# Routed feed-forward on one core: chosen rows moved by indirect DMA instead of one-hot matmuls

**Trace summary.** How to read it: one execution, slowest core, us unless ns; L and a number is a source line. 1 busy time by engine, 2 the same in 40 slices (tenths; PEclk the granted TensorE clock), 3 DMA queues, 4 the chain that set the end, 5 groups by cost and what they waited for, 6 DMA issues and landing times. The chain is left out here.

```text
span 899.1 us, 14253 instructions
## 1 busy us (share of the span) xinstructions
PE 732.8 (82%) x4632; PEld 651.4 (72%) x4632; DVE 679.5 (76%) x1558; ACT 516.1 (57%) x956; POOL 363.2 (40%) x242
## 2 busy tenths in 40 slices
PE   3998899637849999978989999989536756999996
PEld 2787788526739999976767787778435646999996
DVE  5588997787775778757459999999788686676653
ACT  5443344146764656555778988878425764656643
POOL 2734322077433353312156543353328633443320
PEclk9999999868979999998999999999757886999999
DMA  9101000000020000000000000000000001000101
GB/s 348 68 1 52 0 0 1 0 1 0 1 82 1 1 0 0 1 1 1 1 0 1 1 1 0 0 0 1 1 0 1 1 22 61 26 24 23 47 24 48
DMA packets 8638, 18.98 MB, mean 21 GB/s; under 512 B 768, under 2 KB 5376, under 8 KB 7952
## 3 DMA queue, kind: packets, MB, share of 16 engines
q1 hardware_dynamic: 8448, 18.39, 5.8%
q10 hardware_dynamic: 144, 0.02, 0.0%
HBM read 14.17 MB, written 4.23 MB: 20 GB/s over the span
## 5 line engine op out<-in xcount | busy, mean ns | idle before, releaser
L1276 ACT ACTIVATE h_gh<-h_hid,g_vec 128x256 fp32r<-128x256 f32 x128 | 60.9, 476 | 98.8 <-PE h_hid L83 98.7
L1339 DVE TENSOR_TENSOR h_gl<-h_hid,h_gh 128x512 fp32r<-128x512 f32 x64 | 43.8, 687 | 65.9 <-ACT h_hid L1277 64.8
L83 PE MATMUL h_yg<-g_w_h,h_gh 128*128 128x256 f32 x256 | 75.4, 295 | 7.3 <-DVE h_gl L1339 6.8
L969 DVE SCALAR_TENSOR_TENSOR l_junk<-l_exp,l_u,l_kth 8x512 f32<-8x512 f32 x100 | 73.8, 738 | 4.6 <-ACT l_exp L895 1.3
L1856 POOL TENSOR_TENSOR h_si<-h_si,h_xc 128x512 f32<-128x512 f32 x21 | 35.9, 1733 | 98.9 <-ACT h_si L1654 98.9
L83 PE MATMUL h_hid<-h_yg_h,g_w_h 128*128 128x256 f32 x256 | 71.5, 279 | 1.3 <-DVE h_yg_l L1331 1.3
L83 PE MATMUL h_yg<-g_w_l,h_gh 128*128 128x256 f32 x256 | 72.1, 282 | 0.0
L83 PE MATMUL h_yg<-g_w_h,h_gl 128*128 128x256 f32 x256 | 72.0, 281 | 0.0
L83 PE MATMUL h_hid<-h_yg_l,g_w_h 128*128 128x256 f32 x256 | 71.2, 278 | 0.0
L83 PE MATMUL h_hid<-h_yg_h,g_w_l 128*128 128x256 f32 x256 | 71.1, 278 | 0.0
L1733 DVE SCALAR_TENSOR_TENSOR h_xc<-k_light,g_vec,h_xc 128x512 f32<-128x512 f32 x72 | 65.4, 972 | 1.8 <-ACT h_xc L1644 1.0
(11 more groups left out here) (315 smaller groups left out, 2617.2 us busy)
## 6 DMA issues: line engine op xcount, KB each, us to landing
k_keys<-key_rows SPq DMA_DIRECT2D x14, 256.0 KB, 4.5
out<-g_x SPq DMA_DIRECT2D x7, 512.0 KB, 2.9
g_x<-in_x SPq DMA_DIRECT2D x2, 1536.0 KB, 11.9
raw_ff<-in_w SPq DMA_DIRECT2D x2, 1152.0 KB, 16.9
raw_ff<-in_gw SPq DMA_DIRECT2D x1, 1152.0 KB, 5.2
g_x<-in_x SPq DMA_DIRECT2D x2, 512.0 KB, 5.2
raw_qkv<-in_qkv SPq DMA_DIRECT2D x1, 768.0 KB, 5.6
raw_ff<-in_iw SPq DMA_DIRECT2D x1, 768.0 KB, 4.3
```

What stands on the lines that cost most here:

```text
L83: mm = nc.tensor.matmul(out, st, mv, start=first and n == 0, stop=last and n == len(flat) - 1, skip_group_check=True)
L969: nc.vector.scalar_tensor_tensor(w.junk[:, :], exps, u, w.kth[:, :], ALU.min, ALU.mult, accum_out=w.u[:, (j + 1) % 2:(j + 1) % 2 + 1]).the ...
L1276: nc.scalar.activation(w.gh[:, p % 2, u % 2, :], whole, ACT.Gelu, bias=g.b1[:, u:u + 1])
L1339: nc.vector.tensor_tensor(w.gl[:, p % 2, :, :], hid[p % 2][:, :].rearrange("p (u s) -> p u s", u=2), w.gh[:, p % 2, :, :].bitcast(F32), AL ...
```

**Old kernel.**

| | us |
|---|---|
| time, median of 3 runs (899.8 to 904.22) | 902.72 |
| the profiled execution's own time | 900.87 |
| its span | 899.1 |
| busy: TensorE matmul | 732.8 (82%) |
| busy: TensorE weight load | 651.4 (72%) |
| busy: VectorE | 679.5 (76%) |
| busy: ScalarE | 516.1 (57%) |
| busy: GpSimd | 363.2 (40%) |

**Computes.**

```python
x = x + attn_a(layernorm(x))
x = x + ffn(layernorm(x))
x = x + hawk(layernorm(x))          # the gated recurrence
x = x + ffn(layernorm(x))
# ffn(x), per batch of 512 tokens:
light_out = ffn_light(x)                                    # every token, hidden 128
sel_scores, sel_idx = coor_descent_route(x, token, 256)     # 50 iterations over 512 scores, then top 256
routed = x[batch_range, sel_idx]
routed_out = ffn_heavy(routed) * sel_scores[..., None]      # 256 chosen tokens, hidden 1024
heavy_out = zeros_like(x).at[batch_range, sel_idx].set(routed_out)
return light_out + heavy_out
```

**Patch.** Each light batch's normed rows are also written to a DRAM tensor of 4,096 rows, `tokens`. Instead of a one-hot matrix, TensorE spreads the ranks along the free axis, and VectorE finds for each of the 256 slots the number of its token. GpSimd gathers the chosen rows by indirect DMA, and TensorE transposes them. The heavy output is copied out of PSUM by ScalarE (the bias comes in by a matmul), scattered to `tokens` by indirect DMA, loaded back as 512 rows by SyncE and added to `x` by VectorE. Batches 0 and 1 are ranked and gathered at the end of the light part. The hidden units of the heavy part have four banks and the accumulator two, and the last two down products of a batch stand in the next batch's body. In the light part the low half of every batch's rows comes from TensorE and ScalarE, where before VectorE made every other one, and the light loop goes by single batches.

```diff
+def spread_ranks(nc, pe, f, b, to, s, g, kept):
+    n = B * f + b
+    pe.wait_ge(s.b_rank, RANK * (n + 1) - 1)
+    pe.wait_ge(s.b_num, IDX_STEPS * n)
+    for t in range(T):
+        mm = nc.tensor.transpose(to[:, t * P:(t + 1) * P], kept.rank[:, t:t + 1].broadcast_to([P, P]), g.ident[:, :])
+    mm.then_inc(s.b_rr, 1)
...
-def one_hot(nc, v, f, b, one, s, kept):
-    for t in range(T):
-        nc.vector.tensor_scalar(one[:, t, :], kept.slots[:, :], kept.rank[:, t:t + 1], None, ALU.is_equal).then_inc(s.b_one, 1)
+def chosen_rows(nc, v, f, b, par, rank_rows, s, kept):
+    for k in range(SLOTS):
+        v.wait_ge(s.b_num, IDX_STEPS * n + k)
+        nc.vector.scalar_tensor_tensor(kept.ind[:, :], rank_rows[:, :], kept.slots[:, k:k + 1], kept.tokens[:, :],
+                                       ALU.is_equal, ALU.mult, accum_out=kept.num[:, k:k + 1]).then_inc(s.b_num, 1)
+    v.wait_ge(s.b_num, IDX_STEPS * n + SLOTS)
+    nc.vector.tensor_scalar(kept.idx[:, b, :], kept.num[:, :], first, None, ALU.add).then_inc(s.b_num, 1)
+    nc.vector.tensor_scalar(kept.to_gather[:, par, :], kept.num[:, :], first, None, ALU.add).then_inc(s.b_num, 1)
+
+def gather_rows(nc, pool, f, b, par, token_rows, s, kept):
+    for k in range(SLOTS):
+        nc.gpsimd.indirect_dma_start(kept.y[:, 0, par * SLOTS + k, :], None, token_rows.flat[:, :], bass.IndirectOffsetOnAxis(ap=kept.to_gather[:, par, k:k + 1], axis=0),
+                                     bounds_check=B * N - 1, oob_is_err=False).then_inc(gathers(par, s), 16)
...
 # light part, TensorE
-            pairs(body, pe)
+            for b in range(B):
+                rest(b, b % PAIR)
+                if b >= PAIR:
+                    down(b - 2, b % PAIR)
+                if b + 1 < B:
+                    turn(b + 1, (b + 1) % PAIR)
+                up(b, b % PAIR)
+            down(B - 2, 0)
...
+            spread_ranks(nc, pe, f, 0, rank_rows, s, g, kept)
+            spread_ranks(nc, pe, f, 1, rank_rows, s, g, kept)
 # light part, SyncE
+            for b in range(B):
+                sp.wait_ge(s.f_y, n0 + b + 1)
+                sp.dma_start(token_rows.tiles[:, b * T:(b + 1) * T, :], kept.y[:, b % PAIR, :, :]).then_inc(s.f_ys1 if b % PAIR else s.f_ys0, 16)
 # light part, VectorE, in and behind the iterations
-                    if j in BESIDE[i]:
-                        lo_y(BESIDE[i][j])
...
-            one_hot(nc, v, f, 0, one, s, kept)
+            chosen_rows(nc, v, f, 0, 0, rank_rows, s, kept)
+            v.wait_ge(r.r_next, 16 * (f + 1))
+            for t in range(T):
+                rank(nc, v, f, 1, t, kept.keys[:, 1, :], s, g, kept)
+            coefficients(nc, v, f, 1, s, kept)
+            chosen_rows(nc, v, f, 1, 1, rank_rows, s, kept)
 # light part, GpSimd, last
+            gather_rows(nc, pool, f, 0, 0, token_rows, s, kept)
+            gather_rows(nc, pool, f, 1, 1, token_rows, s, kept)
...
 # heavy part, TensorE
+            def turn(b, par):
+                pe.wait_ge(gathers(par, s), gathered(n, par))
+                pe.wait_ge(s.b_ygl, n)
+                for k in range(KC):
+                    for t in range(SLOTS):
+                        mm = nc.tensor.transpose(yg[:, k * CHOSEN + t * P:k * CHOSEN + (t + 1) * P], kept.y[:, 0, par * SLOTS + t, k * P:(k + 1) * P], g.ident[:, :])
+                mm.then_inc(s.b_tr, 1)
...
+            def body(b, par, prev2, prev, more, more2):
+                up(b, par, 0)
+                if prev:
+                    down(b - 1, 1 - par, 2)
+                up(b, par, 1)
+                if prev:
+                    down(b - 1, 1 - par, 3)
                 if more:
-                    gather(b + 1)
-                down(b, 0)
-                up(b, 2)
-                if prev:
-                    scatter(b - 1)
-                down(b, 1)
-                up(b, 3)
-                if more:
-                    turn(b + 1)
-                down(b, 2)
-                down(b, 3)
+                    turn(b + 1, 1 - par)
+                up(b, par, 2)
+                if more2:
+                    spread_ranks(nc, pe, f, b + 2, rank_rows, s, g, kept)
+                down(b, par, 0)
+                up(b, par, 3)
+                down(b, par, 1)
 # heavy part, ScalarE
+            def output(b, par):
+                act.wait_ge(s.b_dn, PAIRS * (n + 1))
+                act.wait_ge(s.b_sca, 16 * SLOTS * n)
+                nc.scalar.activation(o[:, :, :], acc[par][:, :].rearrange("p (k c) -> p k c", k=SLOTS), ACT.Copy).then_inc(s.b_o, 1)
 # heavy part, VectorE
+            def body(b, par, prev2, prev, more, more2):
                 lo_gelu(b, 0)
+                if more2:
+                    ranks(b + 2, range(T))
+                lo_gelu(b, 1)
+                if more2:
+                    coefficients(nc, v, f, b + 2, s, kept)
+                if more:
+                    lo_gathered(b + 1, 1 - par)
+                if more2:
+                    chosen_rows(nc, v, f, b + 2, par, rank_rows, s, kept)
+                lo_gelu(b, 2)
+                if prev2:
+                    combine(b - 2)
+                lo_gelu(b, 3)
                 if prev2:
                     moments(b - 2)
 # heavy part, GpSimd
+            def scatter(b):
+                wait_apart(pool, g.loaded, s.b_sca, 16 * SLOTS * n)
+                nc.gpsimd.tensor_copy(w.to_scatter[:, :], kept.idx[:, b, :]).then_inc(s.b_ids, 1)
+                wait_apart(pool, g.loaded, s.b_ids, n + 1)
+                wait_apart(pool, g.loaded, s.b_o, n + 1)
+                for k in range(SLOTS):
+                    nc.gpsimd.indirect_dma_start(token_rows.flat[:, :], bass.IndirectOffsetOnAxis(ap=w.to_scatter[:, k:k + 1], axis=0), o[:, k, :], None,
+                                                 bounds_check=B * N - 1, oob_is_err=False).then_inc(s.b_sca, 16)
...
                 if prev:
-                    lo_out(b - 1)
+                    scatter(b - 1)
                 if more2:
-                    split_y(b + 2)
-                    join(b + 2)
+                    gather_rows(nc, pool, f, b + 2, par, token_rows, s, kept)
+                join(b)
 # heavy part, SyncE
+            def load(b):
+                sp.wait_ge(s.b_x, T * (n0 + b))
+                sp.wait_ge(s.b_sca, 16 * SLOTS * (n0 + b + 1))
+                sp.dma_start(back[:, :, :], token_rows.tiles[:, bass.ds(b * T, T), :]).then_inc(s.b_ld, 16)
```

More of the change, by code:

```diff
@@ L18 @@
 F32R = mybir.dt.float32r
+U32 = mybir.dt.uint32
 ALU = mybir.AluOpType
@@ L52 @@
 KEY_SCALE = 2.0 ** 64
-SEL_STEPS = 4
+SEL_STEPS = 2
+IDX_STEPS = 4
+LO = 32
+SLOTS = CHOSEN // P
 SCORE_STEPS = 7
@@ L598, in _ @@
             pool.wait_ge(ws.ld_small, 4 * 16)
+            nc.gpsimd.memset(att.blank[:, 0:P], 1.0).then_inc(ws.w_bias, 1)
+            pool.wait_ge(ws.w_bias, 1)
+            nc.gpsimd.tensor_copy(g.ones[:, :], att.blank[:, 0:P]).then_inc(ws.w_bias, 1)
+            pool.wait_ge(ws.w_bias, 2)
+            nc.gpsimd.memset(att.blank[:, :], 0.0).then_inc(ws.w_bias, 1)
+            pool.wait_ge(ws.w_bias, 3)
+            for n, (to, whole) in enumerate(((g.b2l, att.raw_b2l), (g.b2h, att.raw_b2h))):
+                done = 3 + 4 * n
+                nc.gpsimd.tensor_copy(to[:, :], att.blank[:, :]).then_inc(ws.w_bias, 1)
+                pool.wait_ge(ws.w_bias, done + 1)
+                nc.gpsimd.tensor_copy(to[0:1, :], whole[0:1, :]).then_inc(ws.w_bias, 1)
+                nc.gpsimd.tensor_copy(to[LO:LO + 1, :], whole[LO:LO + 1, :]).then_inc(ws.w_bias, 1)
+                pool.wait_ge(ws.w_bias, done + 3)
+                nc.gpsimd.tensor_tensor(to[LO:LO + 1, :], whole[LO:LO + 1, :], to[LO:LO + 1, :].bitcast(F32), ALU.subtract).then_inc(ws.w_bias, 1)
+                pool.wait_ge(ws.w_bias, done + 4)
             bias(0)
@@ L742, in light_phase @@
         w = tensors(ctx, nc, f"l{f}_",
[L743 to L747, removed]
+                    gf=([P, PAIR, N], F32), gh=([P, PAIR, N], F32R), gl=([P, PAIR, N], F32R), yt_h=([P, KC, N], F32R), yt_l=([P, KC, N], F32R),
+                    row=([B, N], F32), kth=([B, 1], F32), u=([B, 2], F32), u0=([B, 1], F32), parts=([B, PARTS], F32), lu=([B, PARTS], F32), log=([B, 1], F32),
+                    A=([B, 1], F32), top=([B, 1], F32), minus=([P, P], F32R))
+        yt_h, yt_l = [[part[:, :].rearrange("p (k n) -> p k n", k=KC), spare[:, :, :]] for part, spare in ((kept.rows_h, w.yt_h), (kept.rows_l, w.yt_l))]
+        junk = kept.ind[0:B, :]
         d = kept.keys[0:B, 0, :]
-        gh = kept.one[:, :].rearrange("p (j n) -> p j n", j=PAIR)
-        one = kept.one[:, :].rearrange("p (t n) -> p t n", t=T)
+        gh = w.gh
+        count = kept.ind[:, :].bitcast(U32)
         scale = tensors(ctx, nc, f"s{f}_", **{n: ([P, B * T], F32) for n in "ve sd r c d e q rstd".split()})
@@ L862, in _ @@
             sp.wait_ge(r.r_keys, 16 * (f + 1))
-            for b in range(1, B):
```

(120 more changed lines are left out.)

372 lines of the change are left out of this document (134 added, 238 removed).

**After the run.** Change in run time: -3.9%.

The changed kernel takes 868.2 us (863.07 to 868.91), the kernel before, timed beside it, 902.43: a ratio of 0.9609, with a 95% interval of 0.9585 to 0.9632. The profiled execution has a span of 866.0 us against 899.1, 33.1 us less.

A forecast was written before the change was run, and what follows sets the result against it. The prediction took TensorE to bound the heavy part before and VectorE after. From 902.7 us it took 44 for the heavy batches and added 8 for longer ends, the light part's terms set equal: 867 us, range 838 to 895.

The forecast's parts named there:

- TensorE bounds the heavy part before, and would need 12.6 us a batch after: Heavy part: TensorE busy 16.38 of 17.10 us (closing), 16.62 of 17.30 (opening); without gather and scatter, about 12.6 a batch.
- VectorE becomes the limit, at 14 us in the closing loop and 15.7 in the opening one: Heavy loops: VectorE's period after the change, with gaps, 14 us closing and 15.7 us opening, the latter with the moments.
- The 2.1 us of the coefficient: VectorE in the heavy part: the coefficient's 2.1 us, counted beside two new passes like the ranking's (3.1 us for four).
- Four indirect DMAs a batch fit if each holds GpSimd under 2.7 us: GpSimd in the heavy part: keeps the 2.9 us join; four indirect DMAs fit if each holds it under about 2.7 us.
- The way of being slower that I named: Heavy part: each indirect DMA holds GpSimd 4 us, period 19 us, time about 930 us; chance of slower 0.13.
- 28 us from the loops: Six batches of each heavy part gain some 3 us (closing) and 1.6 us (opening), together 28 us.
- 16 from the last batches: Last two batches of each heavy part, with no ranking: a gain of about 4 us each, 16 us.
- 8 for the longer ends: End of each heavy part: scatter and reload replace the matmuls' 1.92 us, 4 us longer, twice, 8 us.
- The light part's 5 us a time: Light part: VectorE's low parts leave the iteration, a gain of some 5 us each time.
- batch 1's ranking and the first gather's round trip: Behind the light part's key write, whose rows take 6.09 us to land: a cost set equal to the low parts' gain.

**Why the total was right and several of its terms were not.**

The main cause: the one-hot gather, scatter and turning no longer stand in TensorE's stream, which set the heavy parts. With that much TensorE work put back on constants, and nothing else, the changed kernel took 925.7 us instead of 868.2, more than the 902.4 before the change, and its loops went from 12.5 and 14 us a batch to 17.2. The forecast of 867 us met the measured 868.2 by luck, through errors that cancel.

- *TensorE bounds the heavy part before, and would need 12.6 us a batch after.* Right: a batch of the closing loop takes 12.5 to 12.9 us, with TensorE busy in all of it.
- *VectorE becomes the limit, at 14 us in the closing loop and 15.7 in the opening one.* Wrong in the closing loop, mis-sized in the opening one. In the closing loop VectorE is busy some 9.9 us of 12.9, and TensorE sets the period. Two parts of the 14 us failed. The 2.1 us of the coefficient, the small instruction that scales the selection, I took for work; by the traces nearly all of it is a wait for GpSimd (shown in the last section), and the same instruction takes 0.15 us in the changed kernel. And about 3 us of the 14 were gaps that no row stood for: 11.74 us busy before, less 1.1 for the one-hot matrix and 1.4 for the output addition, with 1.6 for the two new passes, make 10.8. In the opening loop VectorE does set the period, at some 14 us: without the moments for the next layer norm that loop took 12.7. There 1.0 us of such a wait for GpSimd came back, in the copy of the moments.
- *Four indirect DMAs a batch fit if each holds GpSimd under 2.7 us.* Right: 1.0 us each. The way of being slower that I named, 4 us each, did not come near.
- *28 us from the loops and 16 from the last batches, less 8 for the longer ends: 36.* Measured 49.4, from two terms that were both too small. Up to TensorE's last product the heavy parts fell by 66.2 us, not 44. Their ends grew by 16.8 us, not 8. The closing end grew by 5.4, near the 4 forecast, by another path than I saw: the last two reloads share one buffer and follow each other, 4.4 and 4.2 us, with the additions between. The opening end grew by 11.4: the last batch's output was out of PSUM by 381.1 us, but its scatter stands in GpSimd's order behind the preparation of the recurrence's rows and started at 392.1. What issuing it first would give was not tested.
- *The light part's 5 us a time against batch 1's ranking and the first gather's round trip: equal.* Wrong on both sides. The light parts gave 9.4 us each. The low parts that left VectorE, 5.1 us of its time, are 2.2 of that: put back, with the first window's logarithm one batch later, they lengthened a light part by no more. Without them VectorE waits 5.7 us for ScalarE's logarithms. The other 7 us I did not price. VectorE had waited 8.8 us for ScalarE's high parts, and waits 1.0 us for them in the new light loop with the low parts put back; that points to the loop by single batches and its doubled buffers, but neither was tested alone. On the other side the way from the key product to the first heavy product grew by 13.6 us each time, not 5. It is one chain of ranking, spreading by TensorE, choosing and fetching. Spreading the first ranks one product earlier took 3.4 us off it and brought the kernel to 860.1 us; fetching the second batch later took 4.6 off it but gave 6.8 back in TensorE's wait for those rows.
- *Attention and the recurrence were left out of the sum, and so put at nothing.* They took 7.9 us more in the profiles, and the cause stays open. In the changed kernel's profile TensorE's granted clock is 0.91 between 120 and 160 us, where the profile before has 1.00, and over eight profiles attention tended to be longer where the mean clock in it was lower. What made it fall was not found. With eleven small GpSimd instructions moved away from the start of attention, the light part began 1.3 us earlier, which is within the spread of the profiles without that move.

So the spans fell by 33.1 us where 36 were forecast: 22.2 more than forecast up to TensorE's last products, less 8.8 for the longer ends of the heavy parts and 16.3 for the terms that I had set to cancel or left out (8.4 in the light parts and the ways to the first heavy product, 7.9 in attention and recurrence).

**What to carry to other kernels.**

When an engine is full in a loop, price a change by what leaves that engine's stream, and then look for the next engine with the waits taken out of its busy time: a small instruction with a duration ten times its size elsewhere may be waiting, not working, so look at what ends when it ends. Here moving data by indirect DMA paid inside a loop that looks two batches ahead, where its latency is hidden; ahead of the loop the same steps form a bare chain, so put each step of that chain as early as its inputs allow. Behind the loop, look at what stands ahead of the last transfer in the order of the engine that issues it: here 11 us passed between the output and its scatter. A stretch that two terms were assumed to cancel in deserves its own row-by-row sum.

**What the runs showed of the hardware.**

**A VectorE instruction waits inside its own duration for GpSimd.** The timeline of the kernel before, start us and duration, VectorE and GpSimd:

```profile
822.17 2.87 POOL L1425 TENSOR_TENSOR g_x<-g_x,k_light  x1
...
822.93 2.13 DVE L1115 SCALAR_TENSOR_TENSOR k_coef<-k_rank,k_sel 128x4 f32 x1
```

The coefficient ends at 825.06 us, GpSimd's addition at 825.04. The timeline of the changed kernel has the same in its end:

```profile
844.86 4.07 DVE L1298 SCALAR_TENSOR_TENSOR g_x<-k_keys,k_coef,g_x 128x256 f32<-128x256 f32 x4
845.04 2.41 POOL L1344 TENSOR_TENSOR g_x<-g_x,k_light 128x1024 f32<-128x1024 f32 x1
```

Four additions that take 1.68 us for the next batch take 4.07 here, beside GpSimd's 2.41; the longest single one of them in the trace is 2.88 us against a median of 0.48. In the opening loop of the changed kernel a copy of the moments takes 1.21 us and ends at 342.85 us, GpSimd's addition at 342.81; at the end of that part, with GpSimd idle, the same copy takes 0.17 us. The Trainium skill states, in SBUF — State Buffer, Who interferes with whom, that a VectorE instruction with two SBUF inputs contends with a GpSimd instruction that reads SBUF, and it calls the ports that they share an exclusive lock. The traces agree: the coefficient reads ranks and selection from SBUF, and takes 2.13 us beside GpSimd's addition and 0.15 us without one. No run took GpSimd's addition away alone.

**An indirect DMA of 128 rows of 1 KB.** It holds GpSimd 1.0 us, with 0.3 us to the next, and from issue to landing it takes 2.7 to 5.1 us, median 3.1, to gather and 2.4 to scatter. The Trainium skill, in DMA: Bandwidth & Descriptors, Anatomy of one DMA — SWDGE (gpsimd) path, fits 2.0 us and a term for the bytes, which would be 2.3 us for these 131,072 bytes (an estimate from that page). The scatter agrees; the gather took longer here, and the measured 3.1 us decides.
